# Local layers: third up product moved behind the transposes and scores, its gate between two halves of the masks

## The chip, the cores and the metric

The kernel runs on one core of a Trainium2 chip. The metric is the device time of one execution in microseconds, as a median over runs. One core has TensorE (PE: matmuls, and the loading of their weights, PEld), VectorE (DVE), ScalarE (ACT), GpSimd (POOL) and SyncE (SP), which here issues the transfers. Each engine works through its own queue in order, and the engines meet at semaphores: an instruction adds to one when it is done, and a `wait_ge` in front of another holds the whole queue of that engine until the count is there.

## The reference, cut to what matters

The reference is four residual steps on a tensor x of 4 x 512 x 128: a causal attention with 32 heads, two local layers (attention in a window of 64 and a gated feed-forward), a relative attention and a second feed-forward. The change is in the two local layers. Cut to the core, one of them is:

```
h = shift_token(x)
q, k, v = split(h @ wqkv)                  # 8 heads of 64
q, k = rotary_xpos(l2norm(q) * qs, l2norm(k) * ksc)
o = local_attention(q, k, v)               # softmax over the own and the previous window
x = x + o @ wo
h = layernorm(shift_token(x)) * lg + lb
a, g = split(h @ w1 + b1)                  # 341 hidden columns each
x = x + (a * gelu(g)) @ w2 + b2
```

## The kernel before

Each stage has its own block of engine programs. The local layers are `local_items` (L854). An item is one tile of 128 tokens of one of 4 sequences in one of 2 layers: 32 items. Attention is done by item, the feed-forward by pair of items (16 pairs, `HC` = 3 chunks of 128 hidden columns each).

The order is a software pipeline written out by hand. Each engine has a loop `for n in range(SLOTS)` over 41 slots. In slot n it does the projection of item n, the transposes of q and k, the scores, masks and exponentials of item n - 1, the transposes of the probabilities and the values of item n - 2, and the output product of item n - 3. On even slots from 6 on, `up_pair(n)` (L903) gives the pair whose feed-forward is done, named p; on odd ones there is a `down` product. So only even slots hold the work that is moved here: slots 6 to 36.

TensorE in an even slot: `project`, `turn_out`, `turn_qk`, `up(p, 0)`, `up(p, 1)`, `turn_p(.., 0)`, `out_product`, `up(p, 2)` (L1086), `turn_p(.., 1)`, `scores`, `turn_x` of item n + 1, `values`. `turn_p(i, 1)` (L987) transposes heads 4 to 7 into the same bank as heads 0 to 3 and waits until ScalarE has copied those away. `up(p, k)` (L1038) makes value and gate columns of chunk k in the bank `UB[k]`, which is O1, V, O1 (L906); the third chunk takes the bank of the first and waits for the first gate.

ScalarE in an even slot: `square` twice, `take_v`, `take_out`, `take_qk`, `gelu(p, 0)`, `gelu(p, 1)`, `take_p(.., 0)`, `gelu(p, 2)` (L1180), `take_p(.., 1)`, `take_x`, `exps`. A table load stands in front of the first gelu and of the first exponential.

VectorE in an even slot: `divide`, `scale_keys`, `statistics`, `rope`, `square_sums`, `gate(p, 0)`, `residual`, `gate(p, 1)`, `gate(p, 2)` (L1368), `mask` (L1370) with 8 instructions, one for each head. `gate` (L1308) multiplies the up product's value half with the gelu.

What waits for the gates: `turn_x` (L941) writes bank V, and `values` (L998) banks O0 and O1. Both wait until all three gates of every pair up to the current slot's are done:

```
905    turns_before, ups_before, downs_before = (lambda n, k=k: min(max((n - k) // 2, 0), PAIRS) for k in (4, 5, 6))
946                if ups_before(i.n):
947                    pe.wait_ge(h_done, HC * ups_before(i.n))
1005                if ups_before(slot + 1):
1006                    pe.wait_ge(h_done, HC * ups_before(slot + 1))
```

In slot n `turn_x` is called for item n + 1, so `ups_before` is (n - 4) // 2 there, the number of pairs up to and with this slot's.

Of the kernel before, what the change touches and what calls it, by code (L numbers as in the profile page):

```python
# [611 lines left out]
FL, FH, FD = 2, 8, 64  # L612
# [3 lines left out]
HP = FH // 2  # L616
# [237 lines left out]
def local_items(nc, s, X, ps, c, tt):  # L854
# [41 lines left out]
    items = [Item(n) for n in range(ITEMS)]  # L896
# [4 lines left out]
    has = lambda n: 0 <= n < ITEMS  # L901
# [6 lines left out]
    with nc.Block() as block:  # L908
# [31 lines left out]
        def _(pe):  # L940
# [127 lines left out]
            for n in range(SLOTS):  # L1068
                h, p, q = turn_pair(n), up_pair(n), down_pair(n)
                if has(n):  # L1070
                    project(items[n])
                if has(n - 3):
                    turn_out(items[n - 3])
                if has(n - 1):
                    turn_qk(items[n - 1])
                if p is not None:
                    up(p, 0, n)
                    up(p, 1, n)
                if q is not None:
                    down(q, n)  # L1080
                if has(n - 2):
                    turn_p(items[n - 2], 0)
                if has(n - 3):
                    out_product(items[n - 3])
                if p is not None:
                    up(p, 2, n)  # L1086
                if has(n - 2):
                    turn_p(items[n - 2], 1)
                if has(n - 1):
                    scores(items[n - 1])  # L1090
                if h is not None:
                    turn_h(h, n)
                if has(n + 1):
                    turn_x(items[n + 1])
                if has(n - 2):
                    values(items[n - 2], n)

        @block.scalar
        def _(act):
            def take_x(i):  # L1100
                act.wait_ge(x_tr, i.n + 1)
                at = P * i.t
                nc.scalar.copy(hT[0:FW, i.b, at:at + P], ps[0:FW, V, 0:P]).then_inc(hT_ev, 1)
                nc.scalar.copy(hT[FW:D, i.b, at + 1:at + 1 + P], ps[FW:D, V, 0:P]).then_inc(hT_ev, 1)

            def square(i):
                n = i.n
                if n >= 2:
                    act.wait_ge(ss_done, n - 1)
                for j, bank in enumerate((Q, K)):  # L1110
                    act.wait_ge(qk_ready, 2 * n + j + 1)
                    nc.scalar.activation(SQ[:, n % 2, FI * j:FI * j + FI], ps[:, bank, :], ACT.Square).then_inc(sq_done, 1)

            def take_v(i):
                n = i.n
                act.wait_ge(v_ready, n + 1)
                if n >= 4:
                    act.wait_ge(pv_done, n - 3)
                    act.wait_ge(vs_in[n % 4], vs_total(items[n - 4]))
                nc.scalar.copy(Vb[:, n % 4, :, 0:FD], ps[:, V, :].rearrange("p (h e) -> p h e", e=FD)).then_inc(v_ev, 1)  # L1120

            def take_h(p):
                l = 2 * p // TT
                act.wait_ge(hn_tr, p + 1)
                nc.scalar.activation(hT2[:, p % 2, :], ps[:, V, 0:2 * P], ACT.Identity, scale=lgb[:, l, 0:1],
                                     bias=lgb[:, l, 1:2]).then_inc(hn_ev, 1)

            def take_out(i):
                n = i.n
                act.wait_ge(oT_ready, n + 1)  # L1130
                if n >= 2:
                    act.wait_ge(y_ready, n - 1)
                nc.scalar.copy(oT[:, n % 2].rearrange("p j n -> p (j n)"), ps[:, T, :]).then_inc(oT_ev, 1)

            def take_qk(i):
                n = i.n
                act.wait_ge(qkT_ready, n + 1)
                nc.scalar.copy(qT[:, n % 2].rearrange("p h n -> p (h n)"), ps[:, S0, :]).then_inc(qT_ev, 1)
                at = FW + P * i.t
                nc.scalar.copy(kT[:, :, i.b, at:at + P], ps[:, S1, :].rearrange("p (h n) -> p h n", n=P)).then_inc(kT_ev, 1)  # L1140

            def take_p(i, half):
                n = i.n
                act.wait_ge(pt_ready, 2 * n + half + 1)
                if n >= 2:
                    act.wait_ge(pv_done, n - 1)
                nc.scalar.copy(PT[:, n % 2, HP * half:HP * half + HP, :].rearrange("p h n -> p (h n)"), ps[:, T, :])\
                    .then_inc(pt_ev, 1)

            def exps(i):  # L1150
                n = i.n
                for h in range(FH):
                    act.wait_ge(sm_done, FH * n + h + 1)
                    row = Sm[:, n % 2, h, :]
                    nc.scalar.activation(row, row, ACT.Exp, scale=-1.0, bias=nb[:, n % 2, h:h + 1]).then_inc(exp_done, 1)

            def gelu(p, k):
                l, m = 2 * p // TT, HC * p + k
                act.wait_ge(up_ready, m + 1)
                if m >= 2:  # L1160
                    act.wait_ge(h_done, m - 1)
                nc.scalar.activation(G[:, k % 2, :], ps[:, UB[k], 2 * P:4 * P], ACT.Gelu, bias=b1[:, l, 1, k:k + 1]).then_inc(gelu_done, 1)

            take_x(items[0])
            for n in range(SLOTS):
                h, p = turn_pair(n), up_pair(n)
                if has(n):
                    square(items[n])
                    take_v(items[n])
                if has(n - 3):  # L1170
                    take_out(items[n - 3])
                if has(n - 1):
                    take_qk(items[n - 1])
                if p is not None:
                    gelu(p, 0)
                    gelu(p, 1)
                if has(n - 2):
                    take_p(items[n - 2], 0)
                if p is not None:
                    gelu(p, 2)  # L1180
                if has(n - 2):
                    take_p(items[n - 2], 1)
                if h is not None:
                    take_h(h)
                if has(n + 1):
                    take_x(items[n + 1])
                if has(n - 1):
                    exps(items[n - 1])
# [39 lines left out]
        def _(v):  # L1228
# [34 lines left out]
                by = rr[:, n % 4, FH:2 * FH].rearrange("p (h o) -> p h o", o=1).to_broadcast([P, FH, FD])  # L1263
                nc.vector.scalar_tensor_tensor(k3, k3, -0.125, by, ALU.mult, ALU.mult).then_inc(kmul_done, 1)

            def mask(i):
                n = i.n
                v.wait_ge(s_ready, n + 1)
                if n >= 2:
                    v.wait_ge(pt_ready, 2 * (n - 1))  # L1270
                    v.wait_ge(exp_done, FH * (n - 1))
                for h in range(FH):
                    hp, z = h // 2, h % 2
                    nc.vector.tensor_tensor_reduce(
                        out=Sm[:, n % 2, h, :], in0=ps[:, S0 + z, P * hp:P * hp + P], in1=band[:, min(i.t, 1), :],
                        scale=rr[:, n % 4, h:h + 1], scalar=-BIG, op0=ALU.add, op1=ALU.min,
                        accum_out=nb[:, n % 2, h:h + 1]).then_inc(sm_done, 1)
# [43 lines left out]
            def residual2(p):  # L1321
                v.wait_ge(y2_ready, p + 1)
                x2 = pair_of(xb[:], p)
                nc.vector.tensor_tensor(x2, x2, ps[:, O1, 0:2 * P].rearrange("p (j n) -> p j n", n=P), ALU.add).then_inc(r2_done, 1)
# [20 lines left out]
            for n in range(SLOTS):  # L1345
                p, q, last = up_pair(n), down_pair(n), down_pair(n - 1)
                if has(n - 3):
                    divide(items[n - 3])
                if has(n - 1):
                    scale_keys(items[n - 1])  # L1350
                if has(n - 4):
                    statistics(items[n - 4])
                if last is not None and last >= PAIRS // 2:
                    last_residual(last)
                if has(n):
                    rope(items[n])
                    square_sums(items[n])
                elif has(n - 4):
                    normalise(items[n - 4])
                if p is not None:  # L1360
                    gate(p, 0)
                if q is not None:
                    residual2(q)
                if has(n - 3):
                    residual(items[n - 3])
                if p is not None:
                    gate(p, 1)
                    gate(p, 2)  # L1368
                if has(n - 1):
                    mask(items[n - 1])  # L1370
                if q is not None and q >= PAIRS // 2:
                    last_statistics(q)
            v.wait_ge(fin_done, PAIRS // 2)
# [708 lines left out]
```

## Time and profile before

| | us |
|---|---|
| median of 3 runs | 1652.02 |
| lowest, highest | 1649.31, 1660.16 |
| the profiled execution | 1658.03 |
| its span, first to last instruction | 1656.2 |

In the profile, times are microseconds from the start of the span, and L958 is line 958 of the kernel. The local layers lie between some 690 and 1088 us. The profile can be cut into slots at the first projection matmul (L958) of each. A group of the timeline merges instructions of one line that follow one another; the bracket behind it gives how long its engine was idle before it and which instruction ended that. The ends of matmuls are modelled, so a group of matmuls reaches a little into the next one.

### The profile page before, as it was taken

To read this page: it belongs to the slowest core of one execution; us is meant where nothing else is said; L and a number is where in the kernel's file an instruction comes from. 1 tells how busy PE (TensorE), PEld (TensorE's weight loads), DVE (VectorE), ACT (ScalarE), POOL (GpSimd) and SP (SyncE) were. 2 spreads that over 40 slices of the span, in tenths; PEclk is the share of its full clock that TensorE was granted. 3 is DMA by queue.
4 is the path that set the end of the run, shared out by engine and by line. 5 is a ranking of instruction groups with operands and counts; after the bars stand their busy time and mean duration, and the time that the engine had idled before them with its cause. 6 is when DMAs were issued, how large, how long until landed. Compare 5 with 4: busy or idle time off the path is not lost. (4 is left out here: it accounts for less than half of the span.)

```text
span 1656.2 us, 36758 instructions
## 1 busy us (share of the span) xinstructions
PE 1459.3 (88%) x12580; PEld 927.0 (56%) x12580; DVE 1196.1 (72%) x3703; ACT 1123.4 (68%) x2689; POOL 449.3 (27%) x474
## 2 busy tenths in 40 slices
PE   4689899889899886589999999779999999999996
PEld 2256555556556554256777767645555555555564
DVE  4377777777777764578887888655778878868855
ACT  1167776667677673468888887637788877777842
POOL 0333333333333321455545555220000000000001
PEclk9599999999999997699999999987999999999998
DMA  1577778787787773211111111009999999999920
GB/s 42 155 191 195 188 189 190 183 194 192 183 196 183 186 179 129 71 36 28 29 22 29 32 28 24 11 15 299 313 322 317 293 307 312 299 301 301 316 86 26
DMA packets 154904, 272.97 MB, mean 165 GB/s; under 512 B 27920, under 2 KB 31200, under 8 KB 154592
## 3 DMA queue, kind: packets, MB, share of 16 engines
q1 hardware_dynamic: 154720, 270.63, 58.0%
q8 instruction: 102, 1.67, 0.4%
q14 instruction: 82, 0.67, 0.1%
HBM read 148.03 MB, written 112.98 MB: 158 GB/s over the span
## 5 line engine op out<-in xcount | busy, mean ns | idle before, releaser
L519 ACT ACTIVATE a_Pm<-a_Pm,a_nm 128x272 f32<-128x272 f32 (+3 forms) x512 | 266.7, 570 | 168.4 <-DVE a_nm L441 168.2
L441 DVE CUSTOM_DVE_ANT_0 a_Pm<-ps,a_mask 128x272 f32<-128x272 f32 (+3 forms) x512 | 237.7, 502 | 94.2 <-PE ps L358 91.5
L1773 ACT COPY r_BD<-ps 128x320 f32<-128x320 f32 x512 | 199.5, 429 | 91.1 <-PE ps L1626 49.3
L1900 DVE CUSTOM_DVE_ANT_0 r_Sx<-ps,r_Sx 128x512 f32<-128x512 f32 x256 | 176.7, 690 | 108.9 <-PE ps L1639 107.1
L1626 PE MATMUL ps<-r_R,r_qv 32*128 32x320 f32 x1024 | 233.1, 494 | 4.7 <-ACT r_BD L1773 3.4
L358 PE MATMUL ps<-a_Kst,a_Qst 128*128 128x272 f32 (+4 forms) x640 | 200.9, 410 | 17.3 <-DMA a_Kst<-bounce 16.9
L1639 PE MATMUL ps<-r_K,r_qu 32*128 32x256 f32 x1024 | 198.3, 433 | 3.4 <-DVE r_nb L1900 3.4
L358 PEld LDWEIGHTS ps<-a_Kst,a_Qst 128*128 128x128 f32 x640 | 113.6, 193 | 148.0 <-issue 62.5
L1780 ACT ACTIVATE r_Sx<-r_Sx,r_nb 128x512 f32<-128x512 f32 x256 | 187.8, 734 | 7.8 <-DVE r_nb L1900 7.8
L1909 DVE COPY r_PT<-ps 128x512 f32<-128x512 f32 x256 | 175.7, 687 | 4.3 <-PE ps L1649 3.5
L373 PE MATMUL ps<-m_ident,a_Pm 128*128 128x128 f32 x1280 | 170.0, 278 | 1.7 <-ACT a_Pm L519 1.2
L1649 PE MATMUL ps<-m_ident,r_Sx 128*128 128x128 f32 x1024 | 169.3, 288 | 0.0
L1649 PEld LDWEIGHTS ps<-m_ident,r_Sx 128*128 128x128 f32 x1024 | 108.1, 141 | 104.5 <-issue 52.6
L373 PEld LDWEIGHTS ps<-m_ident,a_Pm 128*128 128x128 f32 x1280 | 145.3, 142 | 20.0 <-ACT a_Pm L519 10.1
L343 PE MATMUL ps<-a_xnT,a_W 128*128 128x512 f32 x256 | 145.1, 650 | 11.5 <-DVE a_rot L431 6.2
L1626 PEld LDWEIGHTS ps<-r_R,r_qv 32*128 32x128 f32 x1024 | 93.1, 189 | 66.5 <-ACT r_BD L1773 40.5
L602 POOL TENSOR_TENSOR r_n_rstd<-r_n_mv,m_mhalf 128x4 f32<-128x4 f32 x4 | 4.1, 1015 | 450.9 <-DVE r_n_mv L599 450.9
L526 ACT COPY a_PT<-ps 128x384 f32<-128x384 f32 (+1 forms) x256 | 120.9, 521 | 0.3 <-PE ps L373 0.3
L431 DVE SCALAR_TENSOR_TENSOR a_rot<-ps,a_bias,a_tab 128x512 f32<-128x512 f32 x128 | 96.0, 750 | 33.7 <-PE ps L343 22.2
L1662 PE MATMUL ps<-r_PT,r_Vm 128*32 128x128 f32 x2048 | 102.6, 283 | 0.0
L1195 POOL TENSOR_TENSOR f_R<-f_R 128x1024 f32<-128x1024 f32 x32 | 75.6, 2362 | 97.6 <-DVE f_R L1249 97.6
L298 POOL TENSOR_TENSOR a_rot<-a_rot 128x512 f32<-128x512 f32 x64 | 81.9, 1279 | 69.4 <-DVE a_rot L431 69.4
(205 smaller groups left out, 2713.3 us busy)
## 6 DMA issues: line engine op xcount, KB each, us to landing
spill<-r_BD SPq DMA_DIRECT2D x256, 288.0 KB, 5.2
r_Sx<-spill SPq DMA_DIRECT2D x128, 512.0 KB, 5.6
a_Kst<-bounce SPq DMA_DIRECT2D x128, 264.0 KB, 5.0
a_Qst<-bounce SPq DMA_DIRECT2D x128, 256.0 KB, 4.6
bounce<-a_kh SPq DMA_DIRECT2D x32, 264.0 KB, 3.6
bounce<-a_kl SPq DMA_DIRECT2D x32, 264.0 KB, 4.2
bounce<-a_qh SPq DMA_DIRECT2D x32, 256.0 KB, 5.8
bounce<-a_ql SPq DMA_DIRECT2D x32, 256.0 KB, 6.1
```

The source lines that it names most:

```text
L343: nc.tensor.matmul(ps[:, PJ, :], W[:, buf(st), n % 4, :], xnT[:, b * N:(b + 1) * N], start=True, stop=True)\
L358: ins = nc.tensor.matmul(S[:, lo:lo + w], q[:, h, i, P * qt:P * qt + P], k[:, h, i, at:at + w], start=True, stop=True)
L373: ins = nc.tensor.transpose(ps[:, TB + k, P * j:P * j + P], Pm[:, u % 2, qt, at:at + P], c["ident"][:])
L441: nc.vector.tensor_tensor_reduce(out=Pm[:, u % 2, qt, 0:w], in0=S[:, S_of[qt]:S_of[qt] + w], in1=mask[:, N + AV - w:N + AV], scale=-SCALE, ...
L519: nc.scalar.activation(row, row, ACT.Exp, scale=-1.0, bias=nm[:, u % 2, qt:qt + 1]).then_inc(exp_done, 1)
L1626: nc.tensor.matmul(ps[:, BDB[k % 3], 0:HW], qv[rows, n // QUAD % 2, P * lt:P * lt + P], R[rows, r0:r0 + HW], start=True, stop=True).then_i ...
L1639: ins = nc.tensor.matmul(ps[:, AC + n % 2, cols], qu[rows, n // QUAD % 2, P * lt:P * lt + P], K[rows, b, cols], start=True, stop=True)
L1649: ins = nc.tensor.transpose(ps[:, TB + n % 2, P * j:P * j + P], Sx[:, n // 2 % SCRATCH, n % 2, P * j:P * j + P], c["ident"][:])
L1773: nc.scalar.copy(BD[:, m % BUFS, j, HW * half:HW * half + HW], ps[:, BDB[k % 3], 0:HW]).then_inc(bd_ev, 1)
L1780: nc.scalar.activation(row, row, ACT.Exp, scale=-1.0, bias=nb[:, n % 8:n % 8 + 1], accum_out=sums[:, b % 2, lt, h:h + 1]).then_inc(exp_don ...
L1900: nc.vector.tensor_tensor_reduce(out=row, in0=ps[:, AC + n % 2, :], in1=row, scale=-SCALE, scalar=-BIG, op0=ALU.add, op1=ALU.min, accum_ou ...
L1909: nc.vector.tensor_copy(PT[:, quad % 2, g, :, P * lt:P * lt + P], ps[:, TB + n % 2, :].rearrange("p (j n) -> p j n", j=NT)).then_inc(t_ev, 1)
```

## The change

On TensorE the third up product goes behind the second half's transposes and the scores. On ScalarE the third gelu goes behind the second half's copy. On VectorE the masks are made in two calls of four heads each, and the third gate goes between them; the waits of `mask` stay with its first call. No instruction, buffer or wait is otherwise changed, and the waits of `turn_x` and `values` stay as they are.

```diff
@@ -1082,12 +1082,12 @@
                     turn_p(items[n - 2], 0)
                 if has(n - 3):
                     out_product(items[n - 3])
-                if p is not None:
-                    up(p, 2, n)
                 if has(n - 2):
                     turn_p(items[n - 2], 1)
                 if has(n - 1):
                     scores(items[n - 1])
+                if p is not None:
+                    up(p, 2, n)
                 if h is not None:
                     turn_h(h, n)
                 if has(n + 1):
@@ -1176,10 +1176,10 @@
                     gelu(p, 1)
                 if has(n - 2):
                     take_p(items[n - 2], 0)
+                if has(n - 2):
+                    take_p(items[n - 2], 1)
                 if p is not None:
                     gelu(p, 2)
-                if has(n - 2):
-                    take_p(items[n - 2], 1)
                 if h is not None:
                     take_h(h)
                 if has(n + 1):
@@ -1263,13 +1263,14 @@
-            def mask(i):
-                n = i.n
-                v.wait_ge(s_ready, n + 1)
-                if n >= 2:
-                    v.wait_ge(pt_ready, 2 * (n - 1))
-                    v.wait_ge(exp_done, FH * (n - 1))
-                for h in range(FH):
+            def mask(i, heads_):
+                n = i.n
+                if heads_[0] == 0:
+                    v.wait_ge(s_ready, n + 1)
+                    if n >= 2:
+                        v.wait_ge(pt_ready, 2 * (n - 1))
+                        v.wait_ge(exp_done, FH * (n - 1))
+                for h in heads_:
@@ -1365,9 +1366,12 @@
                     residual(items[n - 3])
                 if p is not None:
                     gate(p, 1)
+                if has(n - 1):
+                    mask(items[n - 1], range(HP))
+                if p is not None:
                     gate(p, 2)
                 if has(n - 1):
-                    mask(items[n - 1])
+                    mask(items[n - 1], range(HP, FH))
```

## Rows read from the trace of the kernel before

**Rows 1.** The page: the span of the profiled execution.

```profile
span 1656.2 us, 36758 instructions
```

**Rows 2.** Table of stretches; columns: us, busy by engine (instructions), granted clock, DMA share, GB/s.

```profile
750.28:761.96 11.68, 11.09 (x116) 8.47 (x112) 8.62 (x25) 9.72 (x22) 7.88 (x5) 1.00 0.15 32
875.38:886.56 11.18, 10.38 (x118) 7.85 (x114) 9.65 (x38) 9.03 (x22) 4.66 (x4) 1.00 0.14 31
886.56:898.06 11.50, 11.09 (x115) 8.48 (x112) 8.71 (x25) 9.62 (x22) 7.57 (x5) 1.00 0.14 31
954.57:966.51 11.94, 11.09 (x115) 8.47 (x112) 10.06 (x33) 9.62 (x22) 7.91 (x6) 1.00 0.14 32
1047.90:1060.00 12.10, 9.86 (x104) 8.53 (x104) 7.15 (x31) 8.13 (x16) 1.89 (x3) 0.86 0.03 7
```

**Rows 3.** Timeline of TensorE, slot 18, from 886.56; columns: start, duration, engine, line, operation, idle before.

```profile
889.67 1.04 PE L970 MATMUL ps<-m_ident,f_R 128*128 128x128 f32 x8
890.55 1.89 PE L1052 MATMUL ps<-f_hT,f_w 128*128 128x256 f32 x8
...
894.18 1.13 PE L1052 MATMUL ps<-f_hT,f_w 128*128 128x256 f32 x4 [0.41 <-DVE f_HT L1314]
895.15 0.60 PE L995 MATMUL ps<-m_ident,f_Sm 128*128 128x128 f32 x4
895.68 1.10 PE L983 MATMUL ps<-f_kT,f_qT 64*64 64x128 f32 x32
896.71 0.33 PE L950 MATMUL ps<-m_ident,f_xb 128*128 128x128 f32 x1
...
898.06 2.41 PE L958 MATMUL ps<-f_wqkv,f_hT 128*128 128x512 f32 x5
```

**Rows 4.** Timeline of ScalarE, the same slot and the start of the next.

```profile
893.86 0.58 ACT L1147 COPY f_PT<-ps 128x512 f32<-128x512 f32 x1
895.35 0.47 ACT L1162 ACTIVATE f_G<-ps,f_b 128x256 f32<-128x256 f32 x1 [0.90 <-PE ps L1052]
895.78 0.59 ACT L1147 COPY f_PT<-ps 128x512 f32<-128x512 f32 x1
897.08 0.26 ACT L1103 COPY f_hT<-ps 64x128 f32<-64x128 f32 x1 [0.71 <-PE ps L950]
...
897.64 1.28 ACT L1155 ACT_TABLE_LOAD   x1
898.94 2.44 ACT L1155 ACTIVATE f_Sm<-f_Sm,f_nb 128x128 f32<-128x128 f32 x8
901.41 1.09 ACT L1112 ACTIVATE f_SQ<-ps 128x512 f32<-128x512 f32 x2
```

**Rows 5.** Timeline of VectorE, the same slot: first gate, third gate, two masks, division.

```profile
893.64 0.48 DVE L1314 SCALAR_TENSOR_TENSOR f_HT<-ps,f_b,f_G 128x256 f32<-128x256 f32 x1 [0.39 <-ACT f_G L1162]
...
895.86 0.48 DVE L1314 SCALAR_TENSOR_TENSOR f_HT<-ps,f_b,f_G 96x256 f32<-96x256 f32 x1 [1.14 <-ACT f_G L1162]
896.85 0.35 DVE L1274 CUSTOM_DVE_ANT_0 f_Sm<-ps,f_band,f_rr 128x128 f32<-128x128 f32 x1 [0.51 <-PE ps L983]
...
897.13 0.35 DVE L1274 CUSTOM_DVE_ANT_0 f_Sm<-ps,f_band,f_rr 128x128 f32<-128x128 f32 x1
...
899.03 0.20 DVE L1282 RECIPROCAL f_rs<-ps 128x8 f32<-128x8 f32 x1
```

**Rows 6.** Timelines of ScalarE and TensorE, an odd slot: first half's copy, second half's transposes.

```profile
881.61 0.65 ACT L1147 COPY f_PT<-ps 128x512 f32<-128x512 f32 x1
...
882.41 0.63 PE L995 MATMUL ps<-m_ident,f_Sm 128*128 128x128 f32 x4
```

**Rows 7.** Timeline of TensorE, slot 32, after the last item's projections.

```profile
1048.69 0.66 PE L1021 MATMUL ps<-m_ident,f_on 128*128 128x128 f32 x4 [2.65 <-DVE f_on L1285]
1049.40 1.97 PE L970 MATMUL ps<-m_ident,f_R 128*128 128x128 f32 x8
1051.16 2.70 PE L1052 MATMUL ps<-f_hT,f_w 128*128 128x256 f32 x8
```

## The prediction
> **What bounds the kernel now.** I first read the span on the page [rows 1], then the table of stretches cut at the starts of the projections [rows 2], then the timelines of the three busy engines through one of those stretches [rows 3 to 5]. The change touches only the slots of the local layers that hold an up product, n = 6, 8, ..., 36. Of these, the slots 6 to 30 are 13 that also have transposes, scores, masks and a next item. They come in three lengths: slot 6 takes 11.68 us, the eight slots 8 to 22 take 11.50, and the four slots 24 to 30, where VectorE also has the last residuals, take 11.94 [rows 2]. The odd slots between them take 11.18.
>
> The reader should see in [rows 3, 4] that no engine simply bounds such a slot; a loop through two engines does. TensorE is busy 11.09 of 11.50 us, and ScalarE 9.62. At the end of the slot TensorE turns the next x (L950, 896.71). ScalarE waits 0.71 us for it, copies it (897.08), loads the exponential's table (897.64 to 898.92), runs the eight exponentials (from 898.94) and at 901.41 starts the next squares with nothing idle between [rows 4]. TensorE meanwhile runs the values behind the turn and the next projection at 898.06 [rows 3]. So whatever delays the turn of x delays both: the projection on TensorE, and exponentials, squares and all of the next slot's copies on ScalarE. VectorE's masks begin at 896.85, 2.1 us ahead of the first exponential [rows 4, 5]; they are not what the exponentials wait for, the table and x are.
>
> In front of the turn of x, the order today is: third up product (894.18), second half's transposes (895.15), scores (895.68), turn of x (896.71) [rows 3]. Its gate runs from 895.86 to 896.34 [rows 5], that is under the scores. `turn_x` and `values` both wait for this third gate (L947, L1006), and today find it done 0.37 us early.
>
> **The change part by part.** No instruction is added or taken away; only order changes. I work in offsets from the slot's projection (886.56 in the slot shown), so 898.06 is 11.50.
>
> Step 1, the second half's transposes. They no longer wait behind the third up product, which waited 0.41 us for the first gate and took 0.97 [rows 3]. Now they wait for the first half's copy, which runs from 893.86 to 894.44, offset 7.88 [rows 4]. In the odd slot the same hand-over can be seen: the copy ends at 882.26 and the transposes start at 882.41, 0.15 later [rows 6]. So they start at 8.03 instead of 8.59, 0.56 us earlier. If that hand-over is only as long as VectorE's to TensorE (gate end 894.12, up product 894.18, worked from the same rows), it is 7.94.
>
> Step 2, scores and first masks. The scores start 0.53 later, at 8.56 (895.15 to 895.68, [rows 3]). The first mask started 1.17 after the scores (895.68 to 896.85, [rows 3, 5]), so it comes at 9.73; four masks at 0.27 each end at 10.8. ScalarE's second copy goes into the 0.90 us in which it now idles for the third up product [rows 4]; it costs nothing there.
>
> Step 3, the third up product. It is queued behind the scores, which hold TensorE for 1.03 us (895.68 to 896.71, [rows 3]), so it starts at 9.59 instead of 7.62. Its gelu started 1.17 after it (894.18 to 895.35) and takes 0.47 [rows 4]: 10.76 to 11.23. The gate follows 0.04 later, as now (895.82 to 895.86), and takes 0.48 [rows 5]: 11.27 to 11.75. VectorE has its four masks behind it by 10.8, so it stands idle for some 0.45 us and then still has four masks to do; they end at about 12.8 instead of 12.47.
>
> Step 4, what is late next. The turn of x waits for that gate. With 0.06 for the hand-over it starts at 11.81 instead of 10.15; TensorE, done with the up product at 10.56, idles 1.25 us before it. Behind the turn on TensorE's queue stand the values and the whole next projection. ScalarE takes x 0.37 after the turn (896.71 to 897.08), at 12.18 or so instead of 10.52: later by 1.66. The table load, exponentials and squares follow as they did, and the projection starts at 13.16. The even slot becomes 13.16 us long. The gate that used to lie under the scores has lost its cover, and up product, gelu and gate stand one behind the other on the path.
>
> Step 5, is any of it given back? In the odd slot ScalarE goes without a gap from the exponentials through the squares to the first half's copy at 881.61 (the same run is seen from 898.94 on in [rows 4]; the odd slot's copy in [rows 6]), so it gives nothing back. Steps 1 to 4 do not depend on the first two gates' time, so the slots 24 to 30, in which VectorE runs 0.45 late today, also come to 13.16 and lose less.
>
> Step 6, slot 32 has no next x; only its values wait for the gate. Values then end near offset 13.1 where the masks let VectorE go at 12.47 in today's terms; I estimate 0.7, with 0 and 1.7 as bounds. Slots 34 and 36 have neither transposes nor masks, and keep their order.
>
> The sum: eight slots by 13.16 - 11.50 = 1.66 give 13.3; four by 13.16 - 11.94 = 1.22 give 4.9; slot 6, 13.16 - 11.68, gives 1.5; slot 32 gives 0.7. That is 20.4 us. Against the profiled execution (1658.03 us, with a span of 1656.2) it makes 1678.4 and a span of 1676.6. That execution is 6 us above the median of the runs; the edit costs the same on either, so on 1652.0 I forecast 1672.4, 1.2% slower. Low end: the short hand-over of step 1 (-0.09) and the gelu 1.07 rather than 1.17 behind its product, a further -0.1, take 0.19 from 13 slots, 2.5 us: 17.9. High end: three new hand-overs (scores to up product, gate to turn, gelu to gate between masks) each 0.06 longer than their nearest rows: 13 by 0.18, +2.3 us: 22.7.
>
> **The clock.** TensorE's new idle of 1.25 us is the part I cannot read off directly. In the slots shown the granted clock is 1.00, the 2.4 GHz level. In the stretch 1047.9 to 1060 it is 0.86, so part of it is at 1.2 GHz; there TensorE had first idled 2.65 us, and then eight transposes took 1.97 us instead of 1.04 and the eight up matmuls 2.70 instead of 1.89 [rows 2, 3, 7]. One such drop costs 1.7 us. The gap here is half as long, and TensorE would still be busy 11.09 of 13.16 us, 84%, which makes me keep full clock. The Trainium skill, TensorE: Matmul & The Clock Gate, section "A second HAM failure mode: psum-queue depth-cycling", warns of a kernel whose clock oscillated only because TensorE idled briefly and often between groups of matmuls. The sum is 20.4 without that rule and about 42 with it; this trace does not show which holds, since the slot of [rows 3] has no gap above 0.41.
>
> **The rivals.**
> A, the clock falls once in each of the changed slots: 13 times 1.7 is 22 us on top of 20.4, so 1694. For it speaks the 2.65 us case [rows 7]; against it, the smaller gap and the full clock in the steady slots [rows 2].
> B, part is given back. VectorE's masks now end before the values do, so the next slot's division starts at 0.1 instead of 0.97 behind the projection (masks end 899.03 against a projection at 898.06, [rows 3, 5]). If VectorE, not ScalarE, were last at the rotary products, up to 0.86 per pair would return: 20.4 - 13 by 0.86 = 9.2, so 1661. Against it: ScalarE has no gap there.
> C, not slower: everything behind the scores moves forward with them. The place is the turn of x. If it found the third gate done, it would start right behind the up product at 10.56, and if it had no need of that product's time either, at 9.59, and 0.56 would be won 13 times: -7.3, 1644.7. It decides whether the gate ends before 9.6; I have it at 11.75, more than 2 us late. The waits in L947 and L1006 are unchanged, so I hold this for nearly excluded.
>
> **How the numbers follow.** Forecast 0.80, A 0.06, B 0.09, C 0.05. The likeliest has its own range of 17.9 to 22.7, and medians of three runs that spread over 11 us add some 4 on each side: 1666 to 1679. B reaches below and A above; from 1664 to 1679 no more than 2 in 10 is left out. Over or under 1%, 16.5 us, is about what a measurement of this kernel can tell from no change. Of the forecast one tenth falls under it: slower 0.72 + 0.06 = 0.78. The same: 0.08 of the forecast, B 0.09 and most of C 0.03, 0.20. Faster 0.02.
>
> **What would show it.** Right: even slots of 13.1 to 13.2 us, all 13 alike, odd ones still 11.18; the turn of x idling over 1 us behind the third gate; transposes 0.15 behind the first copy; four masks, a gap of 0.4 to 0.5, the gate, four masks; ScalarE waiting 0.9 or more for x. Wrong: a gate that ends before the scores (C), odd slots that become shorter (B), up products of 2.70 us in the steady slots or a granted clock under 1.00 there (A).

## The result and the profile after

The changed kernel takes 1683.18 us (median of 4 runs, 1677.54 to 1687.35) against 1656.09 us (median of 4, 1649.31 to 1666.43) for the kernel before: a ratio of 1.0146, 95% interval 1.0109 to 1.0182. It is slower, as forecast, but outside the predicted range of 1666 to 1679. The profiled execution has a span of 1679.6 us, 23.4 more than [rows 1].

First the table of stretches of the changed kernel, cut at the projections (columns as in [rows 2]): an even slot of the first layer, an even and an odd one of the second, and one of the last four even slots.

```profile
821.84:835.19 13.35, 11.31 (x114) 8.42 (x112) 9.76 (x32) 9.76 (x22) 7.56 (x5) 1.00 0.07 16
895.20:908.66 13.46, 11.32 (x115) 8.43 (x112) 9.76 (x32) 9.76 (x22) 7.56 (x5) 1.00 0.13 27
908.66:919.73 11.07, 10.33 (x117) 7.85 (x114) 8.69 (x30) 8.92 (x22) 4.66 (x4) 1.00 0.13 31
993.30:1006.76 13.46, 11.32 (x115) 8.43 (x112) 11.12 (x40) 9.76 (x22) 8.26 (x6) 1.00 0.12 25
```

The even slots have gone from 11.50 and 11.94 [rows 2] to 13.35 in the first layer (slot 6: 13.25) and 13.46 in the second, and the last four are as long as the others of their layer. In the second layer TensorE is busy for 11.32 us against 11.09 [rows 2], at a granted clock of 1.00; of the 1.96 us that such a slot has grown, 1.73 are idle. The timelines of slot 18 say where, TensorE's first (it answers to [rows 3]):

```profile
903.23 0.63 PE L995 MATMUL ps<-m_ident,f_Sm 128*128 128x128 f32 x4 [0.82 <-ACT f_PT L1147]
...
904.83 1.13 PE L1052 MATMUL ps<-f_hT,f_w 128*128 128x256 f32 x4
907.24 0.30 PE L950 MATMUL ps<-m_ident,f_xb 128*128 128x128 f32 x1 [1.28 <-DVE f_HT L1315]
...
908.66 1.55 PE L958 MATMUL ps<-f_wqkv,f_hT 128*128 128x512 f32 x3
```

ScalarE's (compare [rows 4]):

```profile
905.99 0.47 ACT L1162 ACTIVATE f_G<-ps,f_b 128x256 f32<-128x256 f32 x1 [1.51 <-PE ps L1052]
907.57 0.26 ACT L1103 COPY f_hT<-ps 64x128 f32<-64x128 f32 x1 [1.11 <-PE ps L950]
```

And VectorE's (compare [rows 5]); L1315 is the gate, L1275 the mask in the new numbering:

```profile
904.96 0.35 DVE L1275 CUSTOM_DVE_ANT_0 f_Sm<-ps,f_band,f_rr 128x128 f32<-128x128 f32 x1 [1.61 <-PE ps L983]
...
906.50 0.48 DVE L1315 SCALAR_TENSOR_TENSOR f_HT<-ps,f_b,f_G 96x256 f32<-96x256 f32 x1 [0.36 <-ACT f_G L1162]
...
908.77 0.21 DVE L1283 RECIPROCAL f_rs<-ps 128x8 f32<-128x8 f32 x1 [0.70 <-PE ps L1013]
```

The chain from the up product over the gelu and the gate to the turn of x has nothing left that hides it: 904.83, 905.99, 906.50, 907.24. TensorE waits 1.28 us for the third gate, where [rows 3] had no wait before the turn, and ScalarE in turn waits 1.11 us for x.

Counting from slot 6's projection to the first matmul of the next stage (748.58 to 1109.96) the local layers take 361.38 us, against 338.53 (750.28 to 1088.81) before: 22.9 us more. All else moved by 0.5 us in sum in this pair of executions. This stretch, called the local part below, carries most verdicts: what lies behind it took between 561 and 574 us in the profiles of this study, though no kernel touches it, and those 13 us are more than several of the effects measured here.

### The profile page after: what moved, and what is told of

It reads as the page before. It is cut to its first block and busy times, and to the rows that moved or that the text cites. A ratio compares the mean times of both kernels' runs of the same rounds, so it can differ in the third digit from the quotient of the medians.

```text
span 1679.6 us, 36758 instructions
## 1 busy us (share of the span) xinstructions
PE 1465.7 (87%) x12580; PEld 930.3 (55%) x12580; DVE 1198.4 (71%) x3703; ACT 1123.8 (67%) x2689; POOL 448.6 (27%) x474
```

## The experiments

Theory T: the change costs what it does because the turn of x and the values stand behind a gate that is now late. Theory S: it is TensorE's new order as such, whatever waits for the gate. Theory M: it is the split of the masks on VectorE. Theory W, on the size: waits queued behind the binding one each cost time.

| kernel | ratio to before, 95% interval | local part, us | against 338.53 |
|---|---|---|---|
| the changed kernel | 1.0146 (1.0109 to 1.0182) | 361.38 | +22.9 |
| VectorE's part alone | 1.0198 (1.0143 to 1.0252) | 373.50 | +35.0 |
| gate ahead of all masks | 1.0122 (1.0088 to 1.0157) | 362.44 | +23.9 |
| changed order, third chunk in bank Q | 1.0049 (1.0018 to 1.0079) | 347.05 | +8.5 |
| old order, third chunk in bank Q | 0.9961 (0.9935 to 0.9987) | 331.65 | -6.9 |
| old order, bank Q, x (odd slots: h) turned ahead of the scores | 0.9857 (0.9807 to 0.9907) | 321.19 | -17.3 |

**VectorE's part alone.** TensorE and ScalarE keep the old order.

```diff
                     gate(p, 1)
-                    gate(p, 2)
                 if has(n - 1):
-                    mask(items[n - 1])
+                    mask(items[n - 1], range(HP))
+                if p is not None:
+                    gate(p, 2)
+                if has(n - 1):
+                    mask(items[n - 1], range(HP, FH))
```

> The kernel before with VectorE's part of the change alone: TensorE and ScalarE keep the old order, the third gate goes between the fourth and fifth mask. Theory T (what costs is that the turn of x and the values stand behind a gate that has become late, by whatever means): masks start at 10.29 behind the projection, four end at 11.37, gate to 11.86, turn of x at 12.0 to 12.1 instead of 10.15. Even slots of 13.4 to 13.5 us, in the last four 13.8 to 13.9, local layers 22 to 27 us longer, about as slow as the full change. Theory S (what costs is the place of the up product on TensorE behind the scores): no more than 5 us.

The local part grew by 35.0 us. S allowed no more than 5, so TensorE's new order is not needed for the loss: a late gate is enough with the old one. In slot 18 (projection at 891.81) the gate runs from 903.19, offset 11.38, and the turn comes at 12.12. Where the clock held, the even slots came to 13.43 and 13.54, and 13.87 in the last four, close to what T had said. But T's total was 22 to 27, and what comes on top has another cause. The even slot and the odd one behind it:

```profile
891.81:905.47 13.66, 11.32 (x115) 8.58 (x112) 9.67 (x32) 9.84 (x22) 7.58 (x5) 0.99 0.12 26
905.47:917.84 12.37, 11.63 (x115) 8.46 (x113) 8.79 (x30) 9.08 (x22) 6.08 (x4) 0.87 0.13 29
```

TensorE's timeline there:

```profile
903.93 0.30 PE L950 MATMUL ps<-m_ident,f_xb 128*128 128x128 f32 x1 [1.89 <-DVE f_HT L1315]
905.47 4.36 PE L958 MATMUL ps<-f_wqkv,f_hT 128*128 128x512 f32 x6
```

The odd slot has a granted clock of 0.87, part of it at 1.2 GHz, and the projection takes 4.36 us; in the changed kernel's slots of 11.07, it took 2.84. Of this kernel's 12 odd slots, 7 are 11.04 to 11.23 long and the others 11.65 to 12.58. In those five, and in slot 31, part of the stretch is at 1.2 GHz. TensorE's own program is that of the kernel before, whose clock held, so the drops come with the idle that the late gate makes: 1.78 to 1.92 us in front of the turn, with the clock falling in some slots only. With the changed kernel's 1.17 to 1.28 us it fell in none of them. The two kernels also differ in where else TensorE idles, so no length of gap is shown to be the limit.

**Gate ahead of all masks.** The changed kernel with TensorE's and ScalarE's part only.

```diff
                     gate(p, 1)
-                if has(n - 1):
-                    mask(items[n - 1], range(HP))
-                if p is not None:
                     gate(p, 2)
                 if has(n - 1):
+                    mask(items[n - 1], range(HP))
                     mask(items[n - 1], range(HP, FH))
```

> The changed kernel, but with the third gate ahead of all eight masks, so that only TensorE's and ScalarE's part of the change is left. Theory T: gate at 11.3 as in the changed kernel, turn of x the same, slots of 13.35 and 13.46 again, local layers 22 to 24 us longer than before; the masks start 2 us later, at 11.7, and end at 13.9, which nobody waits for. Theory M (splitting the masks costs VectorE and sets the time): at least a third of the 23 us comes back.

The local part is 23.9 us longer, with slots of 13.35 and 13.46 and mostly 11.07 in between. M, by which a third of the 23 us would come back, falls. VectorE's timeline (projection at 892.95):

```profile
904.25 0.48 DVE L1315 SCALAR_TENSOR_TENSOR f_HT<-ps,f_b,f_G 96x256 f32<-96x256 f32 x1 [3.14 <-ACT f_G L1162]
```

The gate stands at 11.30 as in the changed kernel; VectorE idles 3.14 us for it, and starting all masks 1.94 us later (11.70 against 9.76) leaves the even slots as they were. The local part is 1.1 us longer than the changed kernel's, 0.9 of it behind slot 31's projection. Placing the gate between the masks neither helps nor hurts once the up product is late.

**Third chunk in bank Q.** The order of the changed kernel. The product gets another bank, so the turn of x waits for the second gate only and the values for the first; the next projection waits for the third, and the product itself for the squares and rotary products that read bank Q.

```diff
-    UB = (O1, V, O1)
+    UB = (O1, V, Q)
... project:
+                if ups_before(n):
+                    pe.wait_ge(h_done, HC * ups_before(n))
... turn_x:
-                    pe.wait_ge(h_done, HC * ups_before(i.n))
+                    pe.wait_ge(h_done, HC * ups_before(i.n) - 1)
... values:
-                    pe.wait_ge(h_done, HC * ups_before(slot + 1))
+                    pe.wait_ge(h_done, HC * ups_before(slot + 1) - 2)
... up, k == 2:
-                else:
-                    pe.wait_ge(h_done, HC * p + 1)
+                elif has(n):
+                    pe.wait_ge(sq_done, 2 * (n + 1))
+                    pe.wait_ge(rope_done, 4 * (n + 1))
```

> The changed kernel with the third up product in bank Q, which is free from the rotary products to the next projection. The turn of x then waits for the second gate alone, the values for the first, and the next projection for the third. The order is that of the changed kernel. Theory T: the turn of x starts right behind the up product near 10.6, ScalarE takes x behind the third gelu at 11.3, exponentials at 13.1 instead of 14.2 behind the projection, next projection near 12.1. Even slots near 12.1, odd ones 11.2 to 11.3, local layers 6 to 11 us longer than before instead of 23. A theory by which the new order as such costs (masks, transposes, clock): 18 us or more longer.

The local part is 8.5 us longer than before instead of 22.9, slots of 11.93 and 11.38. TensorE's timeline, slot 18 (projection at 884.70):

```profile
894.33 1.13 PE L1055 MATMUL ps<-f_hT,f_w 128*128 128x256 f32 x4
895.30 0.27 PE L950 MATMUL ps<-m_ident,f_xb 128*128 128x128 f32 x1
```

The turn follows the up product with no wait, at 10.60. The 14.3 us between the two kernels are what the wait for the third gate costs in this order, net of odd slots that are 0.3 us longer here. For the 8.5 that stay, the trace gives two places. The turn comes 0.45 us later than before (10.60 against 10.15), as the up product now stands right in front of it. And ScalarE is still at the third gelu then, so x is taken 0.57 us behind the turn and not 0.37:

```profile
895.50 0.47 ACT L1165 ACTIVATE f_G<-ps,f_b 128x256 f32<-128x256 f32 x1 [1.51 <-PE ps L1055]
895.87 0.25 ACT L1106 COPY f_hT<-ps 64x128 f32<-64x128 f32 x1
```

Together x is taken at 11.17 against 10.52. No run separates the two.

**Old order, bank Q.** The control: the edit above on the kernel before.

> The kernel before, in its old order, with the third up product in bank Q and the waits that go with it; it no longer waits for the first gate. Theory T: nothing of the 23 us appears, since the gate stays under the scores; the up product comes at 7.2 instead of 7.62 (8.1 in the last four), transposes at 8.2. Even slots 11.1 all alike, local layers 6 to 8 us shorter than before. A theory by which bank Q itself helped the changed kernel (14 us of its 23): more than 10 us shorter.

The local part is 6.9 us shorter, within T's 6 to 8, with even slots of 10.97, all alike. Here bank Q spares the third up product its wait for the first gate (it starts at 7.05 instead of 7.62); in the changed order that wait does not bind, since the product starts at 9.63, and all of its 14.3 us come from the third gate. Between the two kernels in bank Q the new order costs 15.4 us, between the two in the old bank 22.9. So S is right about a part, and T alone is not the whole: the new order costs in either bank, and more where its gate is waited for. Where that part comes from can be read in slot 18. In the old order the third up product (7.05 to the next transposes at 8.03) fills the time until the first half's copy is done. In the new order TensorE idles 0.82 us there, and the product stands 0.97 us long between the scores and the turn, which moves from 9.63 to 10.60; the even slot goes from 10.97 to 11.93. Over 13 slots that is 12.5 of the 15.4 us.

**The turns ahead of the scores.** Bank Q and this order on TensorE, the opposite direction from the change. In even slots the turn of x goes ahead of the scores. In odd slots it is the turn of h, the input of the feed-forward, and the turn of x stays behind them:

```diff
-                if has(n - 1):
-                    scores(items[n - 1])
                 if h is not None:
                     turn_h(h, n)
-                if has(n + 1):
+                elif has(n + 1):
                     turn_x(items[n + 1])
+                if has(n - 1):
+                    scores(items[n - 1])
+                if h is not None and has(n + 1):
+                    turn_x(items[n + 1])
```

> As the run before it, and the turn of x (in odd slots that of h) ahead of the scores instead of behind them: the move in the other direction from the change, with ScalarE fed earlier. Theory T: in even slots ScalarE takes x at 9.4 instead of 10.1, exponentials come 0.7 earlier; in odd slots the turn of h no longer waits behind the scores, x is taken near 9.3 instead of 10.09. Even slots 10.9 to 11.1, odd ones 10.2 to 10.5, local layers 15 to 20 us shorter than before, the whole some 1% faster. Otherwise (VectorE's later masks or GpSimd's norms take over): no faster than the run before it.

It is the fastest kernel of the study, 1637.26 us against 1656.42 for the kernel before, and its local part is 17.3 us shorter, as T had said (15 to 20). Two of its slots, and one of the last four even ones:

```profile
881.37:892.24 10.87, 10.87 (x115) 8.33 (x112) 9.25 (x31) 10.28 (x22) 7.06 (x5) 1.00 0.17 36
892.24:902.22 9.98, 9.91 (x117) 7.83 (x113) 9.00 (x33) 8.33 (x22) 5.26 (x5) 1.00 0.13 31
965.95:978.18 12.23, 11.38 (x114) 8.38 (x111) 10.84 (x39) 10.58 (x23) 7.67 (x6) 1.00 0.15 31
```

TensorE is busy for all of the first and nearly all of the second slot: it has become the bound. ScalarE takes x at 9.18 behind the projection, against 10.52. But the even slots are not where most of the gain lies. Against the kernel before they give 4.3 us, less than bank Q alone does (8.9), while the twelve odd slots give 14.7, and what follows slot 31's projection takes 1.7 back. An odd slot before (projection at 898.06), and in this kernel (892.24):

```profile
907.80 0.30 PE L950 MATMUL ps<-m_ident,f_xb 128*128 128x128 f32 x1 [0.70 <-issue]
```

```profile
899.40 0.38 PE L1037 MATMUL ps<-m_ident,f_hn 128*128 128x128 f32 x2
899.71 1.10 PE L985 MATMUL ps<-f_kT,f_qT 64*64 64x128 f32 x32
900.75 0.32 PE L950 MATMUL ps<-m_ident,f_xb 128*128 128x128 f32 x1
```

Before, the turn of h stood behind the scores, and the turn of x waited 0.70 us behind it, until 9.74. With h turned ahead, the scores cover that wait, and x is turned at 8.51. Of these 1.23 us, 0.32 were won before the second half's transposes (at 6.69 instead of 7.01), where the earlier x of the even slot counts, and 0.91 behind them, where h does. The two moves were made together, so this split is read from one slot's trace and not from a run of each.

The expectation missed in three places. The regular slots are shorter than it had them, 10.82 and 9.94 to 9.99, where it had 10.9 to 11.1 and 10.2 to 10.5. The first even slot is 11.69. And the last four come to 12.2: there VectorE has 10.84 us of work and its first gate comes at 8.56 instead of 7.2.

**The size of the hand-over.** The forecast took 0.06 us from the gate's end to the turn; measured were 0.15 in the first layer and 0.26 in the second, where `turn_x` has one more wait. Three kernels vary the waits of `turn_x` in the changed kernel; each ran once and is read in its slots. The first exchanges the last two:

```diff
-                if ups_before(i.n):
-                    pe.wait_ge(h_done, HC * ups_before(i.n))
                 if i.l:
                     pe.wait_ge(r2_done, (i.n - TT) // 2 + 1)
+                if ups_before(i.n):
+                    pe.wait_ge(h_done, HC * ups_before(i.n))
```

> The changed kernel with the two last waits in front of the turn of x exchanged: the one on the second residual first, the one on the gates last. Theory W (each wait that is queued behind the binding one is only looked at after it, and costs about 0.1 us): in the second layer's slots the turn of x moves from 12.04 to 11.92 behind the projection and the slot from 13.46 to 13.35; in the first layer, where there is no such wait, nothing moves. Otherwise (the slots differ for another reason): 12.04 stays.

Just so: the second layer's slots are 13.35 (one is 13.39). The gate ends at 907.44 and the turn starts at 907.59:

```profile
906.96 0.48 DVE L1315 SCALAR_TENSOR_TENSOR f_HT<-ps,f_b,f_G 96x256 f32<-96x256 f32 x1 [0.37 <-ACT f_G L1162]
```

```profile
907.59 0.30 PE L950 MATMUL ps<-m_ident,f_xb 128*128 128x128 f32 x1 [1.17 <-DVE f_HT L1315]
```

The second puts four more waits behind the gate's:

```diff
                     pe.wait_ge(h_done, HC * ups_before(i.n))
+                    for _ in range(4):
+                        pe.wait_ge(v_ev, i.n)
```

> The changed kernel with four more waits in front of the turn of x, right behind the one on the gates, on a count that was reached long before (the eviction of the values' projection). Theory W (a wait queued behind the binding one costs about 0.11 us each, as the exchange of two waits showed): the turn of x moves from 11.93 to 12.4 behind the projection in the first layer and from 12.04 to 12.5 in the second, even slots by 0.44, local layers some 6 us longer than the changed kernel's 361. Otherwise: less than 0.1 per slot.

W as a price for each wait misses: the turn comes at 11.99 in both layers, 0.06 later than 11.93 in the first and 0.05 earlier than 12.04 in the second, and the local part is 360.8 us, not 367. The same with four different semaphores:

```diff
                     pe.wait_ge(h_done, HC * ups_before(i.n))
+                    pe.wait_ge(sq_done, 2 * (i.n - 1))
+                    pe.wait_ge(rope_done, 4 * (i.n - 1))
+                    pe.wait_ge(add_done, i.n - 1)
+                    pe.wait_ge(ss_done, i.n - 1)
```

> The changed kernel with four more waits behind the one on the gates in front of the turn of x, this time on four different semaphores (squares, rotary products, their sum, sums of squares of the item before), all reached long before. In the earlier kernel with four repeats of one wait only 50 instructions came on for 100 waits, so its waits were partly folded together. Theory W (every wait that is really queued behind the binding one adds about 0.1 us): the turn of x at 12.2 to 12.4 behind the projection in the first layer, even slots 0.2 to 0.45 longer than 13.35. Otherwise (only which wait stands last matters): 11.93 to 12.04.

11.99 once more, and again 36808 instructions instead of 36758, 50 for 100 waits: that the four repeated one count was not the reason. The hand-over, read from the gate's end to the turn over all 13 slots of each kernel, is 0.15 with the gate's wait last, 0.26 with one wait behind it, and 0.21 with four or five. Shown is that a wait behind the binding one can add 0.11 us and that its number does not set the price. What does, stays open.

## Why the prediction was right or wrong, by its steps

**Step 1, right.** The transposes start 0.14 behind the first half's copy, at 8.03, in every changed slot.

**Step 2, right.** Scores at 8.59 (8.56 forecast), first mask at 9.76 (9.73), second copy without cost.

**Step 3, right.** Up product at 9.63 (9.59), gelu at 10.79 (10.76), gate at 11.30 (11.27), with VectorE idle 0.36 before it (0.45 forecast) and four masks behind.

**Step 4, right in mechanism, mis-sized.** This is the step of the sum that failed. The turn came at 11.93 and 12.04, not 11.81: the hand-over of a gate to the third up product (0.06) was the wrong row for `turn_x`, whose own was 0.15 in the first layer and 0.26 in the second. I also kept 0.26 from the turn to the values, and it became 0.34 (907.24 to 907.58). The odd slots of the kernel before, where the turn also waits, already had 0.34. That makes the even slots 13.35 and 13.46 instead of 13.16, and 174.5 us for the 13 of them instead of 171.1. Two are not like the others, against "all 13 alike": slot 6 was 13.25, with 0.24 from the turn to the values, and slot 8 was 13.51, with an odd one of 10.91 behind it.

**Step 5, nearly right.** The odd slots became 11.07 instead of 11.18, which gives 1.4 us back over the twelve: the projection stands 0.11 later against ScalarE's exponentials, which began at 0.88 behind it and now begin at 0.77. The values, and with them the projection, come 0.07 later behind the turn (step 4), and ScalarE takes x 0.34 behind the turn instead of 0.37. It is not the 0.86 of rival B: VectorE does divide at 0.11 behind the projection, but its rotary products still wait for ScalarE's squares, now for 1.72 us against 0.98 before. The last four slots lose less than the rest, as said.

**Step 6** had 0.7 for slot 32 and what follows it; measured from slot 31's projection to the next stage it was 1.2 (52.90 to 54.14), in an end of the stage that varied by up to 2.9 us even between the changed kernel's variants.

**The sum** was 20.4 us and the local part grew by 22.9, just above the high end of 22.7: 2.0 too little in slots 6 to 31, 0.5 behind them. The measured ratio's interval is 18 to 30 us, and holds both. The median lies 4.2 us above the range and 10.8 above the forecast. Of these, 2.5 are the mis-sized hand-overs and slot 32. Another 4.1 are the reference, whose median was 1652.02 when the forecast was made and 1656.09 beside the changed kernel. The remaining 4.2 are not tied to any row. They are within what the untouched part behind the local layers varies by, but no run shows that it is the cause. So the hand-overs alone did not carry the median out of the range. The second term that was too small is the "some 4 on each side" for medians: 8.3 us fell to it, with runs of before that spread over 11.

**The rivals.** A did not happen: the granted clock is 1.00 in the changed slots. The kernel with VectorE's part alone shows drops, with 1.78 to 1.92 us idle before the turn; they cost about 6 us over the twelve odd slots (139.1 us in sum against 132.8). In the Trainium skill, TensorE: Matmul & The Clock Gate, the section "A second HAM failure mode: psum-queue depth-cycling" tells of a clock that oscillated through frequent short idles between groups of matmuls; 13 gaps of 1.17 to 1.28 us did nothing to the clock here, and with 1.78 to 1.92 the clock fell in some slots. What made the difference is not shown. B did not happen either: what came back, 0.11 per pair rather than 0.86, has the other origin of step 5. C was excluded as argued: the third gate ends at 11.78, the scores give way to the up product at 9.63. Even with the wait gone, in bank Q, the new order stays 8.5 us slower than before, because the up product and the third gelu stand in front of x. I had not seen that the third up product filled a wait in its old place.

## What to carry to other kernels

A producer that is moved later in one queue must be followed to everything that waits for its last consumer, not only to its own consumer: here the turn of x waited for a gate of which the diff touches only the place. Ask also what the moved piece covered where it stood: the up product stood where TensorE otherwise waits 0.82 us for a copy. When a hand-written pipeline has a loop through two engines, look which small steps feed the slower one (the turns of x and h, 0.3 to 0.4 us long) and move those forward: with the free bank this gave 17.3 us, against 6.9 for the bank alone, and mostly in the slots that the change had not looked at. And where a wait only protects a bank, look for a free one: in the changed order it took back 14.3 of 22.9 us.

## What the runs showed of the hardware

- The hand-over from VectorE to a TensorE instruction was 0.06 us for the up product with one wait, 0.15 for a turn with its binding wait last, 0.26 with one satisfied wait behind it, and 0.21 with four or five behind it. So four cost less than one, and their number is not what counts.
- TensorE's granted clock held at 1.00 through the slots with gaps of 0.82 and 1.28 us in each 24.5, and fell for part of some slots where the gap before the turn was 1.78 to 1.92 us: a projection of 2.84 us then took 4.36.
- The time of stretches that no edit touched varied by up to 13 us between executions, while most slots of the local layers repeat to 0.03 us. A small effect is better read in the slots than in the total.
